# Fused token mixer and quantised FFN: inputs laid out on the host, and the first layer norm's statistics ahead of the loop

**Profile.** How to read it: one execution, slowest core, us unless ns; L and a number is a source line. 1 busy time by engine, 2 the same in 40 slices (tenths; PEclk the granted TensorE clock), 3 DMA queues, 4 the chain that set the end, 5 groups by cost and what they waited for, 6 DMA issues and landing times.

```text
span 566.4 us, 8235 instructions
## 1 busy us (share of the span) xinstructions
PE 487.9 (86%) x2572; PEld 325.1 (57%) x2572; DVE 458.4 (81%) x591; ACT 369.8 (65%) x521; POOL 155.2 (27%) x214
## 2 busy tenths in 40 slices
PE   1964887888888789976999989999989899699997
PEld 1854666776676577763444444444434344588886
DVE  1462799999999999956999889999979999665553
ACT  1343477887888787544555579999968887534340
POOL 1412297788678867620000000000000000000000
PEclk9986799999999999996999999899999899699999
DMA  8860000010000001010000000000000000144433
GB/s 277 260 169 1 1 20 19 20 38 19 19 27 29 19 20 39 19 56 2 0 0 0 0 0 1 1 0 0 0 1 1 0 0 1 37 123 136 133 126 111
DMA packets 18947, 24.38 MB, mean 43 GB/s; under 512 B 2152, under 2 KB 13420, under 8 KB 18928
## 3 DMA queue, kind: packets, MB, share of 16 engines
q1 hardware_dynamic: 18112, 24.14, 13.2%
q10 hardware_dynamic: 816, 0.00, 0.1%
HBM read 14.70 MB, written 9.44 MB: 43 GB/s over the span
## 4 chain that ended last, share of the span: by engine, by line
PE 40%; DVE 33%; issue 17%; ACT 8%; POOL 1%; DVEq 1%; ACTq 0%; POOLq 0%
PE PSUM L652 20%; PE PSUM L725 13%; DVE BIG L1149 10%; DVE WORK L1145 4%; DVE st L1114 3%; DVE BIG L1314 3%; DVE gmax L1304 3%; PE PSUM L502 2%; ACT WORK L972 2%; DVE WORK L1321 2%; PE PSUM L538 2%; DVE WORK L1130 1%; ACT WORK L1027 1%; ACT WORK L1031 1%; PE PSUM L595 1%
## 5 line engine op out<-in xcount | busy, mean ns | idle before, releaser
L652 PE MATMUL PSUM<-XQ,WT 128*128 (+1 forms) x936 | 208.5, 386 | 13.2 <-ACT WORK L1031 4.7
L652 PEld LDWEIGHTS PSUM<-XQ,WT 128*128 128x128 f16 x936 | 92.4, 99 | 129.0 <-issue 17.4
L538 PE MATMUL PSUM<-BIG 128*128 128x288 f32 x384 | 102.6, 414 | 7.3 <-DVE WT L1110 7.3
L538 PEld LDWEIGHTS PSUM<-BIG 128*128 128x128 f32 x384 | 72.3, 194 | 24.8 <-DVE WT L1110 7.4
L725 PE MATMUL PSUM<-WT,XQ 128*128 128x256 f16 x648 | 72.1, 275 | 0.0
L725 PEld LDWEIGHTS PSUM<-WT,XQ 128*128 128x128 f16 x648 | 63.9, 99 | 8.1 <-issue 0.2
L472 POOL PARTITION_ALL_REDUCE tot<-amax x4 | 1.5, 373 | 229.0 <-DVE amax L1230 229.0
L1149 DVE RECIPROCAL BIG<-BIG 128x579 f32<-128x579 f32 x16 | 59.9, 3745 | 1.6 <-POOL BIG L406 1.6
L941 ACT COPY BIG<-PSUM 128x512 f32 (+1 forms) x54 | 31.6, 585 | 34.7 <-PE PSUM L652 34.7
L555 PE MATMUL PSUM<-BIG,WORK 128*128 128x256 f32 x128 | 34.5, 392 | 22.9 <-DVE WORK L1152 22.9
L1055 ACT ACTIVATE WORK<-BIG,sc 128x1536 int16 (+1 forms) x17 | 26.7, 1574 | 34.1 <-DVE XQ L1415 34.1
(11 more groups left out here) (131 smaller groups left out, 799.6 us busy)
## 6 DMA issues: line engine op xcount, KB each, us to landing
h_scratch<-WORK SPq DMA_DIRECT2D x18, 256.0 KB, 2.0
XQ<-h_scratch SPq DMA_DIRECT2D x18, 256.0 KB, 2.7
XQ<-in_txt SPq DMA_DIRECT2D x16, 256.0 KB, 2.7
out<-WORK SPq DMA_DIRECT2D x16, 256.0 KB, 2.2
WORK<-in_x SPq DMA_DIRECT2D x3, 512.0 KB, 7.6
BIG<-in_L_tok_W SPq DMA_DIRECT2D x1, 768.0 KB, 4.9
BIG<-in_L_ffn_w_gate SPq DMA_DIRECT2D x1, 768.0 KB, 9.5
WT<-in_L_ffn_w_up SPq DMA_DIRECT2D x1, 768.0 KB, 11.1
```

What stands on the lines that cost most here:

```text
L538: last = nc.tensor.matmul(PSUM[:, bank + oh, 0:SEQS * T], projT[n][:, ih, oh * P:(oh + 1) * P], xm[p][:, ih * SEQS * T:(ih + 1) * SEQS * T ...
L652: last = nc.tensor.matmul(PSUM[:, m, :], wT[a][:, ih, m * P:(m + 1) * P], xq[:, bass.ds(j, 1), 2 * b:2 * b + 2, ih, :].rearrange("p j r t ...
```

**Starting point.**

| what | us |
|---|---|
| median of 3 runs (lowest, highest) | 568.95 (566.88, 569.59) |
| span of the profiled execution (its own time was not recorded) | 566.4 |
| VectorE busy in the span | 458.4 (81%) |
| TensorE busy in the span | 487.9 (86%) |
| TensorE, VectorE, ScalarE, GpSimd busy from 120 to 180 us | 51.95, 58.47, 49.76, 45.09 |
| the same from 40 to 60 us | 11.16, 8.54, 8.50, 5.74 |
| VectorE: values of the second FFN weight, four operations | 5.34 (57.46 to 62.80) |
| end of the GpSimd operations of the image norm | 37.03 |

**Reference program.**

```python
# x: (32, 3, 64, 64), txt: (32, 128, 256); all float32, C = 256
p = patches of x                                # (32, 16, 768), 16x16 pixels, 3 channels
h = einsum('bnf,of->bno', p, W) + b + pos_emb   # image tokens
h = concatenate([h, txt], axis=1)               # (32, 144, 256)

y = layernorm(h)                                # the first norm
m = y * time_mix + shift(y) * (1 - time_mix)
k, v, r = m @ Wk.T, m @ Wv.T, m @ Wr.T
k = exp(minimum(k, 60))
num, den = decayed running sums over the tokens of k * v and of k
h = h + (sigmoid(r) * num / den) @ Wo.T

z = act_qdq(layernorm(h))                       # scales over the whole tensor
up, gate = act_qdq(z @ deq(w_up).T), act_qdq(z @ deq(w_gate).T)   # deq: 4 bits, blocks of 32
gate = act_qdq(gate * u16_qdq(sigmoid(gate)))
h = h + act_qdq(gate * up) @ deq(w_down).T
```

**Change tried.** Weights and patches come transposed and side by side from the host (`tokx`, `proj`), text and FFN weights with one row for each partition. The jobs that transposed token weights, patches and attention weights go, with their copies and VectorE's copies of the patches. Text comes in three transfers, of 2, 4 and 10 chunks, and VectorE and GpSimd make the first norm's statistics, scale and shift per transfer, all before the loop. The positional term starts the PSUM sums instead of ending them, and the warm-up products use a tile of zeros. In the head, VectorE's and GpSimd's orders change.

```diff
+TOKX = C + PX * P
+LN1_BATCHES = ((0, 2), (2, 6), (6, NCH))
@@ SyncE
-            (loads of tok_w, x in 3, pos, tok_b, wk, wv, wr, wo; txt in 16; wg, wu, wd)
+            for k in range(KT // 2):
+                sp.dma_start(tok_all[:, 2 * k * TOKX:2 * (k + 1) * TOKX],
+                             tokx[:, 2 * k * TOKX:2 * (k + 1) * TOKX]).then_inc(S[f"tok_in{k}"], 16)
+            def load_txt(k):
+                a, b = LN1_BATCHES[k]
+                sp.dma_start(XQ[:, a * 2 * C:b * 2 * C], txt[:, a * 2 * C:b * 2 * C]).then_inc(S[f"txt_in{k}"], 16)
             load_txt(0)
+            sp.dma_start(proj_all, proj).then_inc(S["attn_in"], 16)
+            load_txt(1)
+            sp.dma_start(raw_ffn[0], wg).then_inc(S["ffn_in0"], 16)
+            load_txt(2)
+            sp.dma_start(raw_ffn[1], wu).then_inc(S["ffn_in1"], 16)
+            sp.dma_start(raw_ffn[2], wd).then_inc(S["ffn_in2"], 16)
@@ GpSimd
-            norm(0, 0, s4=False)
-            norm(1, 1, s4=False)
-            weight_total(0)
+            norm1(0)
+            norm1(1)
             pool.wait_ge(S["img_mv"], 1)
             norm_rows(2, 0, PX, ("img_ve", "img_rs", "img_nm"), 0)
-            weight_total(1)
-            norm(2, 0, s4=False)
+            weight_total(0)
             pool.wait_ge(S["img_e"], 2)
             img_columns(0, 0)
             img_columns(1, 1)
             mix(0, 0)
             img_columns(2, 0)
             mix(1, 1)
+            norm1(2)
+            weight_total(1)
@@ GpSimd, in the step
-                norm(i + 3, 1 - p, s1=a3, s4=s4)
+                if s4:
+                    norm2(i - 1, 1 - p)
@@ TensorE
-            warm_up(WARM[0])
-            prep(0, NTOKW + 1)
+            pe.wait_ge(S["zeros"], 1)
+            warm_up(WARM[0], zeros)
+            tok_pos()
             for f in range(KT):
-                if f < KT - 1:
-                    prep(NTOKW + f + 1, NTOKW + f + 2)
+                if f % 2 == 0:
+                    pe.wait_ge(S[f"tok_in{f // 2}"], 16)
                 tok(f)
-            tok_pos()
-            prep(NTOKJ, NATTJ)
...
-            prep(NATTJ, NLATE)
+            prep(0, NLATE)
             warm_up(WARM[1])
-            pe.wait_ge(S["prep_lo"], NLATE - NATTJ)
+            pe.wait_ge(S["prep_lo"], NLATE)
@@ VectorE
+            def s1(i):
+                nc.vector.memset(scratch[:], 0.0)
+                for s in range(SEQS):
+                    nc.vector.bn_stats(st[3][:, SEQS * i + s, :], XQ[:, i * 2 * C + s * C:i * 2 * C + (s + 1) * C]).then_inc(S["st1"], 1)
+                dve.wait_ge(S["st1"], SEQS * (i + 1))
+                for s in range(SEQS):
+                    ins = nc.vector.bn_aggr(mv[3][:, SEQS * i + s, :], st[3][:, SEQS * i + s, :])
+                ins.then_inc(S["mv1"], 1)
+            def stats_of(k):
+                dve.wait_ge(S[f"txt_in{k}"], 16)
+                for i in range(*LN1_BATCHES[k]):
+                    s1(i)
...
-            s1(0, 0, 0)
-            s1(1, 1, 0)
+            stats_of(0)
...
-            s1(2, 0, 1)
+            stats_of(1)
             weight_steps(0)
...
-            weight_steps(1)
             weight_units(0)
             weight_values(0)
+            stats_of(2)
+            weight_steps(1)
             weight_units(1)
+            weight_values(1)
             dve.wait_ge(S["wdeq"], 1)
-            weight_low(NATTJ, NLATE)
-            weight_values(1)
+            weight_low(0, NLATE)
@@ VectorE, in the step
                 s3a(i, p)
-                if a3:
-                    s1(i + 3, 1 - p, j + 1 + p)
```

More of the change, by code:

```diff
@@ L54, with fused_block @@
 HEAD = 2.0 ** -11
-def fused_block(nc, x, txt, tok_w, tok_b, pos, tdecay, tfirst, tmix, wk, wv, wr, wo, wg, wu, wd, out):
+def fused_block(nc, tokx, posb, chans, proj, txt, wg, wu, wd, out):
     ctx = ExitStack()
@@ L88, in fused_block @@
         gate = BIG[:, :].rearrange("p (m t) -> p m t", m=M)
[L91 to L97, removed]
+        proj_all = cut("BIG", 4 * CH * C)
+        projT = [proj_all[:, k * CH * C:(k + 1) * CH * C].rearrange("p (h o) -> p h o", h=CH) for k in range(4)]
+        tok_all = cut("BIG", KT * TOKX)
+        tok_in = tok_all.rearrange("p (f n) -> p f n", f=KT)
         pos_bias = cut("BIG", PX * C).rearrange("p (x o) -> p x o", x=PX)
-        raw_tok = cut("BIG", CH * KT * P)
-        raw_attn_all = cut("BIG", 4 * CH * C)
-        raw_attn = [raw_attn_all[:, k * CH * C:(k + 1) * CH * C] for k in range(4)]
+        zeros = cut("BIG", P)
         raw_ffn = [cut("BIG", CH * HID), WT[:, 2 * HID:4 * HID], WT[:, 4 * HID:6 * HID]]
@@ L105, in fused_block @@
         rimgT = cut("BIG", CH * B * NIMG).rearrange("p (h s n) -> p h s n", h=CH, n=NIMG)
-        z = [raw_tok[:, k * W:(k + 1) * W] for k in range(2)]
-        xm = [raw_attn_all[:, k * CH * SEQS * T:(k + 1) * CH * SEQS * T] for k in range(2)]
+        z = [cut("BIG", W) for _ in range(2)]
+        xm = [cut("BIG", CH * SEQS * T) for _ in range(2)]
         u = [cut("BIG", W) for _ in range(2)]
@@ L155, in fused_block @@
         epsc = sb("epsc", [P, 1])
-        mhalf = sb("mhalf", [P, 4])
-        lneps = sb("lneps", [P, 4])
+        mhalf = sb("mhalf", [P, SEQS * NCH])
+        lneps = sb("lneps", [P, SEQS * NCH])
         scratch = sb("scratch", [P, 1])
         warm = sb("warm", [P, 1])
[L160 to L165, removed]
+        NORMS = (SEQS, SEQS, PX, SEQS * NCH)
+        st = [sb(f"st{k}", [P, n, 6]) for k, n in enumerate(NORMS)]
+        mv = [sb(f"mv{k}", [P, n, 2]) for k, n in enumerate(NORMS)]
+        rs = [sb(f"rs{k}", [P, n]) for k, n in enumerate(NORMS)]
+        nm = [sb(f"nm{k}", [P, n]) for k, n in enumerate(NORMS)]
+        mn = [sb(f"mn{k}", [P, n]) for k, n in enumerate(NORMS)]
+        ve = [sb(f"ve{k}", [P, n]) for k, n in enumerate(NORMS)]
         xmax = sb("xmax", [P, NALL])
@@ L195, in fused_block @@
         S = {}
-        for name in """ident wtok_in attn_in ffn_in0 ffn_in1 ffn_in2 ximg_in0 ximg_in1 ximg_in2 x_patch sel chan_in pos_in txt_in0 txt_in1
+        for name in """ident attn_in ffn_in0 ffn_in1 ffn_in2 tok_in0 tok_in1 tok_in2 zeros sel chan_in pos_in txt_in0 txt_in1 txt_in2
             decay_e decay_n decay_first omt_ready zeroed
-            prep_t prep_e prep_hi prep_lo wloc wtot wdeq
+            prep_t prep_hi prep_lo wloc wtot wdeq
             tok_psum img_h img_st img_mv img_ve img_rs img_nm img_xn img_t img_e
-            st1 mv1 ve rs nm xn1 t1 xp_txt xp_img am_ready ax_ready xm_ready k_psum v_psum r_psum
+            st1 mv1 ve1 rs1 nm1 ve rs nm xn1 t1 xp_txt xp_img am_ready ax_ready xm_ready k_psum v_psum r_psum
             exp_k tanh_r ke_min kv_ready pn pd fk wkv z_ready u_ready den num rec rw rimg
@@ L244, in prep_jobs @@
             jobs = []
[L245 to L256, removed]
             for n, dst in ((0, wgT), (1, wuT)):
@@ L269, in fused_block @@
         NJ = len(JOBS)
[L270 to L273, removed]
+        NLATE = M // 2
         def prep_bank(n):
@@ L284, in _ @@
         def _(sp):
[L285 to L303, removed]
@@ L305, in _ @@
-            load_txt(0)
[L306 to L310, removed]
+            for k in range(KT // 2):
+                sp.dma_start(tok_all[:, 2 * k * TOKX:2 * (k + 1) * TOKX],
+                             tokx[:, 2 * k * TOKX:2 * (k + 1) * TOKX]).then_inc(S[f"tok_in{k}"], 16)
@@ L367, in norm_rows @@
                 s_ve, s_rs, s_nm = (S[n] for n in names)
-                nc.gpsimd.tensor_tensor(ve[k][:, a:b], mv[k][:, a:b, 1], lneps[:, a:b], ALU.add).then_inc(s_ve, 1)
+                nc.gpsimd.tensor_tensor(ve[k][:, a:b], mv[k][:, a:b, 1], lneps[:, 0:b - a], ALU.add).then_inc(s_ve, 1)
                 pool.wait_ge(s_ve, 2 * i + 1)
-                nc.gpsimd.tensor_tensor(rs[k][:, a:b], ve[k][:, a:b], mhalf[:, a:b], ALU.pow).then_inc(s_rs, 1)
+                nc.gpsimd.tensor_tensor(rs[k][:, a:b], ve[k][:, a:b], mhalf[:, 0:b - a], ALU.pow).then_inc(s_rs, 1)
                 nc.gpsimd.tensor_scalar(mn[k][:, a:b], mv[k][:, a:b, 0], -1.0, None, ALU.mult).then_inc(s_ve, 1)
@@ L374, in norm_rows, with norm1, norm2 @@
                 nc.gpsimd.tensor_tensor(nm[k][:, a:b], mn[k][:, a:b], rs[k][:, a:b], ALU.mult).then_inc(s_nm, 1)
[L376 to L386, removed]
+            def norm1(k):
+                a, b = LN1_BATCHES[k]
+                pool.wait_ge(S["mv1"], b)
+                norm_rows(3, SEQS * a, SEQS * b, ("ve1", "rs1", "nm1"), k)
+            def norm2(i, p):
+                pool.wait_ge(S["mv2"], i + 1)
+                if not (isinstance(i, int) and i < 2):
+                    pool.wait_ge(S["x2_ready"], SEQS * (i - 1))
+                norm_rows(p, 0, SEQS, ("ve", "rs", "nm"), i)
             def img_columns(i, p):
@@ L463, in _ @@
             denominator(NCH - 1, 1)
-            numerator(NCH - 1, 1, lambda: norm(NCH + 2, 0, s1=False))
+            numerator(NCH - 1, 1, lambda: norm2(NCH - 2, 0))
             keep_img(NCH - 1, 1)
```

(148 more changed lines are left out.)

**Outcome.** Slower: a run takes 1.7% more time than it did.

The changed kernel is slower: 578.03 us median against 567.91, a ratio of 1.0167 (95% interval 1.014 to 1.0194). So the change costs 1.4 to 1.9%, clear of the spread of the runs, though small. Its profiled execution took 577.96 us, with a span of 576.2.

A forecast was written before the change was run, and what follows sets the result against it. The prediction took a chain of small steps to bound the head up to 57.60 us, then VectorE's pace the attention loop. Its terms summed as 569 + 10 - 5 = 574 us; it predicted 573 us, 564 to 580.

The forecast's parts named there:

- a head 10 us later: Head, up to the first k, v, r product: it would start at 68 us, some 10 us later than before.
- a loop 5 us shorter: Attention loop: about 0.4 us saved in each of 12 steps, 5 us in all; 11 us if the collision stays away.
- The image norm at 27 us: Head: the image norm would end near 27 us instead of 37, given large transfers and no transposes.
- the forecast's chain: Head, image norm to first product: 7, 5, 9.5, 4.5, 7, 6 and 2 us added, reaching 68 us.
- The loop's steady step: Attention loop: steps of 10.76 us, with GpSimd's mix stretching VectorE's product to 1.85 us, would be the steady pattern.
- The strongest case for faster: Loop and head: loop keeps all 11 us, second all-reduce comes without its 6 us; about 562 us; chance of faster 0.20.

**Why the kernel became slower, and why the prediction was right.**

**The direction was right, and so was the cause in the head; the size came out about twice as large.** The forecast was 573 us (564 to 580), with a chance of 0.57 for slower, from a head 10 us later and a loop 5 us shorter. Measured: 578.03 us, slower by 10.1, from a first product 13.1 us later, a loop 1.2 us shorter and an FFN (the part behind the loop) 2.1 us shorter. The misses in head (3 us) and loop (4 us) point the same way, and only the FFN's 2.1 us, which nobody forecast, made up for some of them. The main cause of the slowdown is the place of the all-reduce that gives the second FFN weight's maximum: behind ten chunks of statistics on VectorE (9.6 us) and their norm on GpSimd (4.6 us), with 6.0 us ahead of it in which GpSimd ran nothing, and VectorE makes the low halves of the transposed weights, for which the first attention product waits, only behind the values made from it. With that all-reduce moved right behind the first one, and all statistics still ahead of the loop, the first product came 11.1 us earlier and the kernel took 567.2 us, as before the change; the norm and the second all-reduce with its idle time, which left the chain, are 4.6 + 6.4 = 11.0 us. With the statistics back in the loop, the engines' old order in the head and only the new layout, it took 569.6 us. Whether the low halves ahead of those values, as before the change, would alone do as much was not tried.

**The image norm at 27 us was the mis-sized term.** The forecast let it end near 27 us on the strength of faster loads. It ended at 31.9 (37.0 before), because the positional products now start the sums and need a selector that GpSimd has ready only at 12.6 us, and the token products behind them ran until 29.1 us. With the positional products at the end again the first attention product came 3.8 us earlier (572.7 us in all). From the image norm on, the forecast's chain summed to 41 us and measured 38.8: all-reduce 6.3 for 7, the first weight's values 5.0 for 5, statistics 9.6 for 9.5, the norm 4.6 for 4.5, the second all-reduce 6.4 for 7, values 5.0 for 6, and the low halves 1.9 for 2.

**The loop's steady step was right, its sum was not.** The forecast took the one step before that had no first-norm statistics but a mix upon VectorE's product (10.76 us, as against 11.15 for the other steps) for the steady pattern. Most steps took 10.8 us, so that part held: statistics of 0.96 us went, and the collision of GpSimd's mix with VectorE's product or clamp grew from about 0.4 us to 1.1 in every step. With the mix moved ahead of the second norm, the pair took 1.2 us instead of 2.3, a step 10.0 us, and the kernel 565.2 us, faster than before the change in spite of the late head. What the forecast had not seen is what the stretched product does to TensorE: it idles up to 2.4 us, its granted clock falls from 2.4 to 1.2 GHz in some steps, and three steps took about 12 us. With four unused products in the idle time the clock stayed at 1.00 and the loop was 3.4 us shorter, 4.6 us under the one before and close to the forecast's 5. Without them 1.2 us of the 5 were left. The clock is thus the step that the forecast's loop term lacked. It fell in three steps behind 2.3 to 2.4 us of idle time, but stayed up behind another of 2.30 us and behind one of 2.64 us in the kernel before; what decides it is open.

**What nobody counted.** The FFN, not touched, took 304.1 us instead of 306.2. 1.7 us of it lie between the last two all-reduces (68.1 against 69.8 us), where the kernel before had a granted clock of 0.83 from 447 to 457 us and the changed one 1.00 from 429 to 489. That stretch took 69.8 us with the new layout and the statistics in the loop, and 68.1 in each of the five other experiments, all with the statistics ahead of the loop, though their FFN started anywhere from 248.7 to 268.9 us. So, in one profile each, it goes with where the statistics are made, and neither with the layout nor with when the FFN starts; by what it comes about is open.

**The strongest case for faster.** The forecast had 562 us if the loop kept all 11 us and the second all-reduce came without its 6 us of idle time. In the changed kernel neither happened: the loop kept 1.2 us, and the 6 us were there. With the second all-reduce right behind the first and the mix ahead of the second norm, both at once, the kernel took 555.1 us.

GpSimd's empty 6 us ahead of an all-reduce agree in length with what the Trainium skill states (GPSIMD Engine Reference, Instruction dispatch): the first call of a freshly loaded kernel pays a code load of about 6 us that no profile instruction shows. Here it was 5.9 and 6.0 us in the changed kernel and 6.1 and 6.3 before, ahead of both all-reduces of the head and not of the first alone; that it is a code load no run shows. That the mix can stretch VectorE's product agrees with the same page of the Trainium skill (GPSIMD Engine Reference, Specifications), by which GpSimd shares its SBUF interfaces with VectorE and gets in the way of instructions with two SBUF inputs or in a two-port mode: the product reads two tiles, and went from 0.76 to 1.84 us. The clamp reads one tile and was stretched too, from 0.49 to 1.56 us; in which mode it ran no run shows.

**What to carry to other kernels.**

Work taken out of a loop must go somewhere: before moving it ahead, follow the chain of the head and see whether it lands in front of something the loop's first product waits for, here an all-reduce that could as well have stood before it. Where GpSimd stands idle for 6 us ahead of a kind of operation, put such operations one behind the other, so that it happens once (two all-reduces in a row had one idle time of 5.9 us ahead of them). When one engine's share of a step shrinks, the other engines' work moves against it; look at which pairs of VectorE and GpSimd operations now overlap, because swapping two GpSimd operations was worth more (12.8 us) than the whole change cost (10.1 us).

**What the runs showed of the hardware.**

- GpSimd ran nothing for 5.9 us ahead of an all-reduce, also when its input had long been there. Behind it a copy followed at once, while the next two-input operation came 6.76 us later (changed kernel, timeline of GpSimd):

```profile
37.81 0.38 POOL L411 PARTITION_ALL_REDUCE wtot<-wloc  x1 [5.91 <-issue]
38.07 0.48 POOL L365 COPY WORK<-BIG 128x64 f32<-128x64 f32 x2
45.31 1.29 POOL L374 TENSOR_TENSOR BIG<-BIG,WORK 128x576 f32<-128x576 f32 x1 [6.76 <-issue]
```

- That empty time was 9.19 us in the run with the new layout and the statistics in the loop, where it fell into the large input transfers (402 GB/s from 20 to 25 us), 6.07 and 6.26 us in the kernel before, with transfers at 184 and 162 GB/s, and 5.9 us with none. That the transfers stretched it is argued from this, not shown.
- GpSimd's power grows with the columns: 0.71 us for two, 1.04 for four, 1.67 for eight, 3.59 for twenty.
- The reciprocal, which reads one tile, took 3.74 us with GpSimd's additions and multiplications on top of it, and also with the mix on top of it; product and clamp did not keep their times under the mix.
- TensorE's granted clock fell behind idle times of 2.3 to 2.4 us in the changed kernel's loop, not each time, and did not fall behind those of 1.6 us and one of 2.64 us in the kernel before.
